# Attention cores: the first unit's operands loaded by the projections' block, the third's after the first unit's maxima

## The diff under test

The buffers of a unit become a class that can load itself. Unit 0's buffers are made before the projections and filled in the projections' block, as soon as batch 0's stores are known to have landed (after the store of item 10 of 32 in a1, of item 6 of 20 in f3). The core begins with the load of unit 1 only; unit 2's load comes after the two stores and loads of unit 0's maxima.

```diff
+class UnitBuffers:
+    def __init__(self, chip, name, hs, st):
...
+        self.q = [chip.sb(f"{name}_q_{c}", [r, hs.H, L], BF16, st) for c, r in enumerate(rows)]
+        self.k = [chip.sb(f"{name}_k_{c}", [r, hs.KH, L], BF16, st) for c, r in enumerate(rows)]
+        self.v = chip.sb(name + "_v", [P, TB, hs.KH * V + VP - V], F32, st)
+        self.s_in = chip.sem(name + "_stack")
+    def load(self, sp, u):
...
 def attention_core(...)
+        buffers = [first] + [UnitBuffers(chip, f"{name}_{i}", hs, st) for i in range(1, NB)]
...
-            for u in range(NB):
-                load(u)
+            load(1)
             for u in range(U):
                 max_rows(u, 0)
                 max_rows(u, 1)
...
-                if u + NB - 1 < U and u >= 1:
+                if u + NB - 1 < U:
                     load(u + NB - 1)
...
 def stage_attention(...)          # a1
+    outer = ExitStack()
+    first = UnitBuffers(chip, name + "_core_0", hs, outer)
...
+                if n == 2 * KD + 2:
+                    for i in range(2):
+                        sp.wait_ge(s_st[i], 16 * KD)
+                        sp.wait_ge(s_vs[i], 16 * UB * TB // 2)
+                    first.load(sp, 0)
...
 def stage_routed_attention(...)   # f3
+    outer = ExitStack()
+    first = UnitBuffers(chip, name + "_core_0", hs, outer)
...
+                if n == KD + 2:
+                    sp.wait_ge(s_st[0], 16 * (KD // 2 + 1))
+                    sp.wait_ge(s_st[1], 16 * (KD // 2))
+                    for i in range(2):
+                        sp.wait_ge(s_vs[i], 16 * TB // 2)
+                    first.load(sp, 0)
```

More of the change, by code:

```diff
@@ L1255, in __init__, with attention_core @@
         self.m = nc.dram_tensor(name + "_max", (self.U, 2, 2, self.H // 2, L), BF16).ap()
-def attention_core(chip, name, hs, add, spare, out=None, parked=None, restore=None):
+class UnitBuffers:
+    def __init__(self, chip, name, hs, st):
+        self.hs = hs
+        V = hs.hd + 1
+        VP = -(-V // 32) * 32
+        rows = [hs.ROWS + 2] + [hs.ROWS] * (len(hs.chunks) - 1)
+        self.q = [chip.sb(f"{name}_q_{c}", [r, hs.H, L], BF16, st) for c, r in enumerate(rows)]
+        self.k = [chip.sb(f"{name}_k_{c}", [r, hs.KH, L], BF16, st) for c, r in enumerate(rows)]
+        self.v = chip.sb(name + "_v", [P, TB, hs.KH * V + VP - V], F32, st)
+        self.s_in = chip.sem(name + "_stack")
+        self.loads = 2 * sum(len(c) for c in hs.chunks) + 1
+    def load(self, sp, u):
+        hs = self.hs
+        for c, pairs in enumerate(hs.chunks):
+            for j, (qp, kp) in enumerate(pairs):
+                rows = slice(j * hs.hd, (j + 1) * hs.hd)
+                sp.dma_start(self.q[c][rows], hs.q[u, qp].rearrange("(h d) t -> d h t", d=hs.hd)).then_inc(self.s_in, 16)
+                sp.dma_start(self.k[c][rows], hs.k[u, kp].rearrange("(h d) t -> d h t", d=hs.hd)).then_inc(self.s_in, 16)
+        sp.dma_start(self.v[:, :, 0:hs.KH * (hs.hd + 1)], hs.v[u]).then_inc(self.s_in, 16)
+def attention_core(chip, name, hs, first, add, spare, out=None, parked=None, restore=None):
     nc, X, XN, ident, identb = chip.nc, chip.X, chip.XN, chip.ident, chip.identb
@@ L1282, in attention_core @@
         R0 = ROWS + 2
-        qS = [[sb(f"q{i}_{c}", [R0 if c == 0 else ROWS, H, L], BF16) for c in range(NCH)] for i in range(NB)]
-        kS = [[sb(f"k{i}_{c}", [R0 if c == 0 else ROWS, KH, L], BF16) for c in range(NCH)] for i in range(NB)]
-        vS = [sb(f"v{i}", [P, TB, KH * V + VP - V]) for i in range(NB)]
+        buffers = [first] + [UnitBuffers(chip, f"{name}_{i}", hs, st) for i in range(1, NB)]
+        qS, kS, vS = [x.q for x in buffers], [x.k for x in buffers], [x.v for x in buffers]
         prob = [[spare[:, (p * G + e) * 2:(p * G + e) * 2 + 2, :] for e in range(G)] for p in range(2)]
@@ L1302, in ps_m @@
             return bank.bitcast(BF16).rearrange("p (q t) -> p q t", q=TB)
-        s_in = [sem(f"stack{i}") for i in range(NB)]
+        s_in = [x.s_in for x in buffers]
         s_one, s_mask = sem("ones"), sem("mask")
@@ L1340, in tile @@
             return (pairs(u, g, p) * G + e) * 2 + j
-        NIN = 2 * sum(len(c) for c in hs.chunks) + 1
+        NIN = first.loads
         @block.sync
@@ L1346, in load @@
             def load(u):
-                i = u % NB
                 if u >= NB:
                     sp.wait_ge(s_pv, 2 * UG * (u - NB + 1) + 2)
[L1350 to L1357, removed]
+                buffers[u % NB].load(sp, u)
             def max_rows(u, hh):
@@ L1382, in _ @@
             for i in range(NB):
-                pool.memset(kS[i][0][ROWS:R0], 1.0).then_inc(s_one, 1)
+                pool.memset(kS[i][0][hs.ROWS:R0], 1.0).then_inc(s_one, 1)
                 pool.wait_ge(s_one, 2 * i + 1)
@@ L1870, in _ @@
                              ps_v[:, t % 2, :].rearrange("p (h d) -> p h d", d=hs.hd)).then_inc(s_vc, 1)
-    attention_core(chip, name + "_core", hs, add=False, spare=X, parked=s_park, restore=restore_x)
+    attention_core(chip, name + "_core", hs, first, add=False, spare=X, parked=s_park, restore=restore_x)
+    outer.close()
     out_projection(chip, name + "_out", wout, bout, s_back)
@@ L2144, in _ @@
                 sp.wait_ge(s_vs[i], 16 * NT // 2)
-    attention_core(chip, name + "_core", hs, add=True, spare=XN, out=out)
+    attention_core(chip, name + "_core", hs, first, add=True, spare=XN, out=out)
+    outer.close()
 class Gains:
```

## The program it belongs to

```python
x = x + _L0_xattn_ref(...); x = x + _L0_ffn_ref(...)
x = x + _L1_xattn_ref(_layernorm(x), ctx_1024, pos, pos, Wq, Wkv, Wout, bout)   # attention "a1"
...
x = x + _L3_ffn_ref(_layernorm(x), W_gate, W_qkv)                               # attention "f3"

# _L1_xattn_ref
q = apply_axial_rope(q, pos_map); k = apply_axial_rope(k, ctx_pos_map)
w = softmax(einsum('bqhd,bkhd->bhqk', q, k) * scale)
return einsum('bhqk,bkhd->bqhd', w, v).reshape(...) @ Wout + bout

# _L3_ffn_ref
att = einsum('bhqd,bkd->bhqk', q, k_shared) / sqrt(hd)      # causal mask, softmax
y = einsum('bhqk,bkd->bhqd', att, v_shared)
```

## The kernel as it stood

| | |
|---|---|
| time, median of 3 | 4458.69 us |
| the profiled execution: time / span | 4457.19 / 4455.4 us |
| TensorE busy | 3589.7 us, 81% |
| VectorE busy | 3101.8 us, 70% |
| SyncE's DMA queue | 324.37 MB, 29.6% of 16 engines' span |
| a1, 1940 to 1960 us (projections) | TensorE busy 20.00 of 20 us, DMA share 0.32, granted clock 1.00 |
| a1, 1980 to 2060 us (core begins) | TensorE busy 37.68 of 80 us, DMA share 1.16 to 1.17, clock 0.50 |
| f3, 4060 to 4080 us (projections) | TensorE busy 20.00 of 20 us, DMA share 0.13 |
| f3, stores of two successive items | 4117.10 and 4127.51 us |

### One profiled run, no edit

How to read it: one execution, slowest core, us unless ns; L and a number is a source line. 1 busy time by engine, 2 the same in 40 slices (tenths; PEclk the granted TensorE clock), 3 DMA queues, 4 the chain that set the end, 5 groups by cost and what they waited for, 6 DMA issues and landing times. The chain is left out here.

```text
span 4455.4 us, 45280 instructions
## 1 busy us (share of the span) xinstructions
PE 3589.7 (81%) x15168; PEld 1712.3 (38%) x15168; DVE 3101.8 (70%) x3845; ACT 1754.5 (39%) x2929; POOL 1264.7 (28%) x838
## 2 busy tenths in 40 slices
PE   5677547999999999667999789755877766689698
PEld 2233224555555555321333344332332222244354
DVE  4999998677877764546886366354658999944464
ACT  4555322222222211333777243354646444321154
POOL 2666634111222110360000100026425666500122
PEclk8999888999999999886999889876998999989899
DMA  3444431133222212256662200010004444411520
GB/s 107 122 131 132 124 94 34 49 96 96 80 73 76 79 61 77 82 124 75 69 73 31 102 5 0 3 59 10 0 6 115 124 124 124 119 45 39 101 43 30
DMA packets 241360, 326.91 MB, mean 73 GB/s; under 512 B 40036, under 2 KB 141158, under 8 KB 240088
## 3 DMA queue, kind: packets, MB, share of 16 engines
q1 hardware_dynamic: 241160, 324.37, 29.6%
HBM read 276.33 MB, written 47.98 MB: 73 GB/s over the span
## 5 line engine op out<-in xcount | busy, mean ns | idle before, releaser
L387 PE MATMUL m_y<-m_H,ident 128*128 128x512 f32 x1024 | 529.9, 646 | 325.9 <-DVE m_H L574 325.8
L504 POOL TENSOR_TENSOR m_dB<-m_du,m_BC 128x1024 f32<-128x1024 f32 x256 | 617.6, 2413 | 393.0 <-DVE m_H L574 376.4
L570 DVE TENSOR_TENSOR_SCAN m_H<-m_dA,m_dB 128x1024 f32<-128x1024 f32 x256 | 583.1, 2278 | 13.0 <-ACT m_dA L483 7.9
L483 ACT ACTIVATE m_dA<-m_delta,m_a_neg 128x511 f32<-128x511 f32 x512 | 331.7, 682 | 484.9 <-DVE m_H L570 484.0
L387 PEld LDWEIGHTS m_y<-m_H,ident 128*128 128x128 f32 x1024 | 189.3, 201 | 641.2 <-DVE m_H L574 463.2
L1587 DVE TENSOR_REDUCE a_core_minus_max<-a_core_a 128x1 f32<-128x512 f32 x512 | 317.1, 683 | 110.5 <-PE a_core_a L1413 110.5
L574 DVE TENSOR_TENSOR m_H<-m_H,m_BC 128x1024 f32<-128x1024 f32 x256 | 356.0, 1391 | 8.8
L1539 ACT ACTIVATE X<-a_core_s 128x512 f32<-128x512 f32 x512 | 264.5, 604 | 114.1 <-PE a_core_s L1413 114.1
L999 POOL TENSOR_TENSOR ctxT<-ctxT,f_scales 128x1024 f32<-128x1024 f32 x48 | 104.2, 2171 | 538.3 <-DVE ctxT L824 538.3
L1065 DVE SCALAR_TENSOR_TENSOR XN<-f_u,f_power_back,XN 128x512 f32<-128x512 f32 x128 | 95.8, 748 | 227.1 <-PE f_u L896 227.1
L1413 PE MATMUL a_core_a<-a_core_k,a_core_q 96*128 96x512 bf16 x512 | 209.4, 412 | 54.3 <-DMA a_core_v<-a_v 41.5
(11 more groups left out here) (391 smaller groups left out, 7260.6 us busy)
## 6 DMA issues: line engine op xcount, KB each, us to landing
m_BC<-bc_rows SPq DMA_DIRECT2D x256, 512.0 KB, 4.8
XN<-in_L_ffn_w_dram SPq DMA_DIRECT2D x72, 256.0 KB, 2.7
ternary<-ctxT SPq DMA_DIRECT2D x96, 128.0 KB, 1.7
a_core_q<-a_q_parts SPq DMA_DIRECT2D x48, 256.0 KB, 18.7
a_core_k<-a_k_parts SPq DMA_DIRECT2D x48, 256.0 KB, 19.5
f_w_tern<-ternary SPq DMA_DIRECT2D x24, 512.0 KB, 6.6
f_core_q<-f_q_parts SPq DMA_DIRECT2D x24, 512.0 KB, 10.9
XN<-in_L_ffn_w_gate_dram SPq DMA_DIRECT2D x24, 256.0 KB, 2.7
```

The lines of the kernel that those rows point to most:

```text
L387: m = pe.matmul(ps_y[:, j, :], ident[:], H[n % NH][:, j, :], start=False, stop=True, skip_group_check=True)
L483: act.activation(dA[n % 2][:, j, 1:], delta[b % 2][:, e, 1:], ACT.Exp, scale=a_neg[:, e, k % N:k % N + 1]).then_inc(s_dA, 1)
L504: pool.tensor_tensor(dB[n % 2][:], du[b % 2][:, h * EH:(h + 1) * EH, :], BC[n % NS][:, 0:1, :].broadcast_to([P, EH, L]), ALU.mult).then_in ...
L570: dve.tensor_tensor_scan(H[n % NH][:].rearrange(flat), dA[n % 2][:].rearrange(flat), dB[n % 2][:].rearrange(flat), 0.0, ALU.mult, ALU.add) ...
```

## On the chip

The edit saved 1.2% of the run time.

With the change the kernel takes 4404.68 us, median of four runs (4402.28 to 4406.63), against 4458.3 us before in the same session: a ratio of 0.9878, 95% interval 0.9861 to 0.9896, so some 54 us less. The profiled execution took 4406.63 us, the longest of the four; its span is 4404.9 us (4455.4 before), so the two traces differ by 50.5 us. The busy times of the engines have not moved: the head of the page after reads

The account below looks back on a forecast made before the run. The prediction held that each attention core opens with loads its own engines wait for, while early loads delay the projections' stores in the same queue: 4458.69 - 54 - 23 + 22 + 1 = about 4405 us, range 4384 to 4427.

Parts of the forecast that it names:

- the price in the first projections: First-stage projections: the 32 us load holds back item 11's store and so item 13, 22 us lost.
- The way to 4480 us: Both projections stop for 32 and 21 us, restarts cost 10 each, cores save only 52; slower was given 0.02.
- The first core, said to save 54 us: First core's start to logits, 93.7 us before: logits can start after the maxima's 39.4 us alone, about 54 less.
- The second core, said to save 23 us: Second core's start to logits, 57.2 us before: the maxima's 32.1 us should remain, about 23 less.
- 2 us for the start: Second core: 2 us allowed for its start, beside the maxima's 32.1 us, within the saving of about 23.
- One item of run-ahead: First-stage projections: one item of run-ahead taken off the buffer's delay of some 25 us.
- the restart: First-stage projections: a restart at the lower clock, included in the 22 us lost.
- The price in the second projections: Second-stage projections: items 10.4 us apart, load 20.7 us, so two buffers nearly hide it: 1 us lost.

## Looking back

### Why the prediction was right

**Forecast and outcome.** 4405 us was forecast (4384 to 4427) and 4404.68 measured. The main cause is that the way from each attention core's first load to its first logits became shorter: 93.66 to 40.40 us in the first core and 57.22 to 34.06 in the second, 76.4 us together, of which the first stage's projections take 25.7 back. The mechanism held. That the sum came out within 1 us is in part luck: the price in the first projections was put 3.7 us too low, and this was made up by 1 us that the second projections were said to lose and did not, and by 2.6 us behind the second core's first logits that the sum did not hold.

The way to 4480 us that the prediction named, both projections stopped for their whole loads and only the first waits saved, did not come: one projection lost 25.7 us, with 2.4 us and not 10 for its restart, the other lost nothing, and the second waits went too.

**The first core, said to save 54 us: 53.3 measured.** Two waits stood one after the other, and both had to go for the whole gain. With the order alone changed (unit 0 loaded at the core's start as before, unit 2 after the maxima) the kernel took 4426.47 us, and the stretch to the logits was 72.9 us: the 33.8 us for unit 0 remained. With the early load alone (units 1 and 2 ahead of the rows of maxima) it took 4436.61 us, and the stretch was 64.1 us: TensorE then waited 23.44 us for rows of 16 KB that stood behind 7 MB. With both, 40.4 us are left, the work for the maxima itself. The two savings here, 20.7 and 29.6 us, add up to 50.3 of the 53.3.

**The second core, said to save 23 us: 23.2 measured.** Here too two waits went. The products for the maxima start 3.3 us after the core's first load instead of 20.7; they wait for GpSimd's mask now, where the prediction allowed 2 us for the start. The stop of 4.42 us between the maxima and the logits went as well. Between the two the maxima take 30.8 us instead of 32.1, so one miss of 1.3 us cancelled the other. With the order alone changed this stretch was 4.9 us shorter than before, with the early load alone 17.8.

**The price in the first projections, said to be 22 us: 25.7 measured.** The mechanism was the one given: the store of item 11 was issued at 1902.92 us behind the 13 loads, and its buffer, wanted 24.9 us earlier, came free at 1923.39 (the prediction had it about 25 us late). What was mis-sized is what was taken off and put on. One item of run-ahead, 4.3 us, was taken off, but TensorE has only some 1.6 us of it (in the step before, ScalarE's copy was done at 1893.40 and the product that reads it began at 1895.00), so 23.3 of the 24.9 us were lost. And 22 us in all leaves 1.3 us for the restart, where TensorE's next six instructions took 2.07 and 3.26 us for what takes 1.02 and 1.88, 2.4 us more; the mean granted clock of these 5 us (1926.9 to 1931.9) was 0.54, near the lower of its two levels, 1.2 and 2.4 GHz. That the place in the queue makes the price, and not the transfers, was shown by issuing the same 13 loads one after each item's store: the projections then took 92.27 us for the stretch that takes 92.26 before and 117.99 with the change, and the kernel 4377.72 us.

The Trainium skill says of the queue, in "DMA: Bandwidth & Descriptors", section "Queues, rings and completion order", that on each DMA engine descriptors of one ring are consumed in ring order, though a later one may finish its write before an earlier one. The trace fits the first part: a store that lands after 2.5 us in the median before took 20.5 us from its issue to its release of the buffer when loads stood ahead of it.

**The price in the second projections, said to be 1 us: none found.** From the store ahead of the load to the core's first load it is 117.90 us, against 118.77 before; with the early load alone, where the same load stands in the same place, it was 118.79. The 0.87 us is no gain of the change: eight products that took 6.27 us in the trace before took 3.70, and eight later ones 5.40 instead of 3.70. Items there are 10.4 us apart, so two buffers cover a load of 21 us; the next key item's store came 3.53 us after the query item's (4020.27 and 4023.80) instead of 1.96 (4044.15 and 4046.11 before), and TensorE did not wait for it.

**What the sum left out.** From its first logits on, the second core is 2.57 us shorter. Before, TensorE stood still for 4.42 us ahead of them, because the load of their rows of maxima was issued only at 4197.41, behind two units. In the 4 us from the first logits on the granted clock was then 0.50, 1.2 GHz, and with the change, where nothing stops TensorE there, it is 1.00, 2.4 GHz. The row before, and the two stretches, before and after (length; busy time of PE, PEld, DVE, ACT, POOL with their instructions; granted clock, DMA share, GB/s):

```profile
4197.41 0.23 SPq L1364 DMA_DIRECT2D f_core_q<-f_max  x1
...
4199.38:4203.38 4.00, 4.00 (x15) 2.03 (x16) 0.29 (x1) 2.25 (x5) 0.80 (x4) 0.50 0.00 0
...
4151.45:4155.45 4.00, 4.00 (x34) 2.49 (x34) 2.76 (x8) 2.96 (x8) 1.82 (x8) 1.00 0.00 0
```

The first eight logits take 1.79 us instead of 3.15, and the next rows of maxima are stored 5.97 us after the first logits instead of 8.57, which is the whole of the 2.57 us. The other runs agree: with the early load alone there was a stop of 4.02 us, the clock was 0.50 again and the rows came after 8.89 us; with the order alone and with the load in pieces there was no stop, and they came after 5.97 us each. Against these 2.57 us stand 2.52 us by which the profiled execution was longer ahead of a1's item 10, and 1.11 us between a1's first logits and f3's item 6. No part of the change is seen there: in the traces of the three other runs the first is 0.4 to 1.1 us longer than before, and the second 0.8 to 2.9 us shorter.

### What to carry to other kernels

A load moved ahead of its use is not free just because TensorE is the busy engine there: find which stores share its queue, when their buffers are wanted again, and how many items the buffers cover. 32 us of loads ahead of a store, with two buffers and 4.3 us per item, cost 25.7 us; with 10.4 us per item and 21 us of loads, or with one load after each store, they cost nothing. And where a small transfer on the critical path shares a queue with prefetches, issue those that are needed last after it: here moving unit 2's load alone made the kernel 30 us faster, of which 20.7, 4.9 and 2.6 us are seen as waits that went and a clock that stayed up.

### What the runs showed that was not expected

During the maxima of the first core, TensorE's granted clock stays at the lower level, 1.2 of 2.4 GHz, for the whole 40 us. With the change, the stretch and the one behind it read (length; busy time of PE, PEld, DVE, ACT, POOL with their instructions; granted clock, DMA share, GB/s)

```profile
2005.00:2045.00 40.00, 35.31 (x64) 6.66 (x65) 36.14 (x61) 1.86 (x2) 21.20 (x6) 0.50 0.94 101
2045.00:2085.00 40.00, 39.01 (x188) 12.00 (x188) 30.51 (x54) 26.93 (x52) 0.00 (x0) 0.84 0.63 62
```

TensorE had been idle for 9.72 us ahead of it. What that costs no run tells. It may be little: the weight loads of these products wait 17.7 us in all for VectorE's reductions, and VectorE is busy 36.14 of 40 us. In the next 40 us the mean clock is 0.84; in the second core it was 0.87 already during the maxima (4117 to 4152 us).

The other surprise is how completely the loads hide once they are in pieces: the DMA share of the 20 us from 1920 on went up to 0.78, from 0.38 before, and the stretch from item 10's store to the core moved by 0.01 us.
